# Looking up three blocks of a DLRM tower: small tables, ids and constants laid out over all 128 partitions

## The diff under test

The six small tables come as one packed array `hot` of 1024 rows each (24 zero rows at the end), so that each partition holds 8 rows; tables, copied ids and one-hots take 128 partitions instead of 125. Two tables come with one DMA. Identity, `ones` and `hot_row` become one array `consts`, loaded on ScalarE's queue; `ids` come laid out by partition. The copied ids lie in six slots of `rows` instead of `z` and `w1_sb`, so GpSimd waits for the comparisons before it gathers into those slots; block 2's tables lie in `h2`. The weights go out after all ids and tables, and `w1` no longer waits for the look-ups. Transposes of the blocks from 8 on stand 2 tiles ahead instead of 4. The place of block 2's look-up in TensorE's order is the same in both kernels.

```diff
-def lead(k):
-    return 2 if k < 8 else 4
+ID_SLOTS = [0, 1, 2, 8, 9, 10]
+LEAD = 2
...
-    PE_AHEAD[FIRST[_k] - lead(_k)].append(("transpose", _k))
+    PE_AHEAD[FIRST[_k] - LEAD].append(("transpose", _k))
...
+        consts_sb = sb("consts_sb", [P, P + 2 * GROUP + HC])
...
-        hot_table = [h1[:, n, :] for n in range(4)] + [w1_sb[:, n, :] for n in range(2)]
-        hot_id = [z[:, n, :].bitcast(i32) for n in range(4)] + [w1_sb[:, 2 + n, :].bitcast(i32) for n in range(2)]
+        hot_tables_sb = [h1[:, 0:2, :], h1[:, 2:4, :], h2[:]]
+        hot_id = [rows[:, s, :, :, :].rearrange("p t a d -> p (t a d)").bitcast(i32) for s in ID_SLOTS]
...
-            def load_table(n):
-                sp.dma_start(hot_id[n][0:HP, :], hot_ids[n:n + 1, :].broadcast_to([HP, B])).then_inc(hot_ids_in[n], 16)
-                sp.dma_start(hot_table[n][0:HP, :],
-                             tables[order[n]].rearrange("(p c) d -> p (c d)", c=HC)).then_inc(table_in[n], 16)
+            def load_ids(n):
+                sp.dma_start(hot_id[n], hot_ids[n:n + 1, :].broadcast_to([P, B])).then_inc(hot_ids_in[n], 16)
+            def load_tables(k):
+                sp.dma_start(hot_tables_sb[k], hot[:, 2 * k:2 * k + 2, :]).then_inc(tables_in[k], 16)
...
-            for n in range(4):
-                load_table(n)
-            load_weights(0)
-            for n in range(4, HOT):
-                load_table(n)
-            load_weights(1)
-            sp.dma_start(ident_sb[:], ident).then_inc(consts_in, 16)
-            sp.dma_start(ones_sb[:], ones).then_inc(consts_in, 16)
+            for k in range(HOT_BLOCKS):
+                load_ids(2 * k)
+                if k == 0:
+                    load_tables(k)
+                load_ids(2 * k + 1)
+                if k > 0:
+                    load_tables(k)
+            for n in range(2):
+                load_weights(n)
...
-            sp.wait_ge(hot_used, HC * HOT_BLOCKS)
             sp.dma_start(w1_sb[:], w1.rearrange("(q p) n -> p q n", p=P)).then_inc(mlp_in, 16)
...
             for k in range(HOT_BLOCKS, NK):
+                if k % ROW_SLOTS in ID_SLOTS and k < HOT_BLOCKS + ROW_SLOTS:
+                    pool.wait_ge(hot_one_done, 2 * HC * (ID_SLOTS.index(k % ROW_SLOTS) // 2 + 1))
...
-            act.dma_start(idx[:], ids.rearrange("(t p) f -> p t f", p=P)).then_inc(ids_in, 16)
-            act.dma_start(hot_row_sb[:], hot_row).then_inc(hot_row_in, 16)
+            act.dma_start(idx[:], ids).then_inc(ids_in, 16)
+            act.dma_start(consts_sb[:], consts).then_inc(consts_in, 16)
...
-                        if c == 0:
-                            pe.wait_ge(table_in[n], 16)
+                        if c == 0 and side == 0:
+                            pe.wait_ge(tables_in[k], 16)
```

More of the change, by code:

```diff
@@ L39 @@
 HC = 8
-HP = HOT_ROWS // HC
+ID_SLOTS = [0, 1, 2, 8, 9, 10]
 GROUPS, GROUP = 4, P // 4
@@ L84, with tower @@
 for _k in range(HOT_BLOCKS, NK):
-    PE_AHEAD[FIRST[_k] - lead(_k)].append(("transpose", _k))
-    ACT_AHEAD[FIRST[_k] - lead(_k)].append(("whole", _k))
+    PE_AHEAD[FIRST[_k] - LEAD].append(("transpose", _k))
+    ACT_AHEAD[FIRST[_k] - LEAD].append(("whole", _k))
     if _k % 2 == 1:
-        ACT_AHEAD[FIRST[_k] - lead(_k)].append(("mixed", _k // 2))
+        ACT_AHEAD[FIRST[_k] - LEAD].append(("mixed", _k // 2))
 for _q, _m in enumerate(BANK_FULL):
     ACT_AHEAD[_m + 1].append(("bank", _q))
-def tower(nc, order, ids, hot_ids, hot_row, tables, kp, w1, b1, w2, b2, w3, dense_t, ident, ones, dense_sel, out):
+def tower(nc, order, ids, hot_ids, hot, tables, kp, w1, b1, w2, b2, w3, dense_t, consts, dense_sel, out):
     f32, i32 = mybir.dt.float32, mybir.dt.int32
@@ L107, in tower @@
         rows = sb("rows", [P, ROW_SLOTS, BT, 2, D])
-        ident_sb = sb("ident_sb", [P, P])
-        ones_sb = sb("ones_sb", [P, 2 * GROUP])
+        consts_sb = sb("consts_sb", [P, P + 2 * GROUP + HC])
         dense_sel_sb = sb("dense_sel_sb", [DENSE, GROUPS, GROUP])
@@ L124, in tower @@
         y = sb("y", [1, B])
-        hot_row_sb = sb("hot_row_sb", [P, HC])
-        hot_table = [h1[:, n, :] for n in range(4)] + [w1_sb[:, n, :] for n in range(2)]
-        hot_id = [z[:, n, :].bitcast(i32) for n in range(4)] + [w1_sb[:, 2 + n, :].bitcast(i32) for n in range(2)]
+        ident_sb, ones_sb = consts_sb[:, 0:P], consts_sb[:, P:P + 2 * GROUP]
+        hot_row_sb = consts_sb[:, P + 2 * GROUP:]
+        hot_tables_sb = [h1[:, 0:2, :], h1[:, 2:4, :], h2[:]]
+        hot_id = [rows[:, s, :, :, :].rearrange("p t a d -> p (t a d)").bitcast(i32) for s in ID_SLOTS]
         hot_one = prod[:, 4:8, :, :]
@@ L139, in tower @@
         ids_in = sem("ids_in")
-        hot_row_in = sem("hot_row_in")
         consts_in = sem("consts_in")
+        dense_in = sem("dense_in")
         mlp_in = sem("mlp_in")
@@ L145, in tower @@
         hot_ids_in = [sem(f"hot_ids_in_{n}") for n in range(HOT)]
-        table_in = [sem(f"table_in_{n}") for n in range(HOT)]
+        tables_in = [sem(f"tables_in_{k}") for k in range(HOT_BLOCKS)]
         y_zero = sem("y_zero")
@@ L180, in load_weights @@
                              kp[:, first * P:stop * P]).then_inc(weights_in[n], 16)
-            for n in range(4):
-                load_table(n)
-            load_weights(0)
-            for n in range(4, HOT):
-                load_table(n)
-            load_weights(1)
-            sp.dma_start(ident_sb[:], ident).then_inc(consts_in, 16)
-            sp.dma_start(ones_sb[:], ones).then_inc(consts_in, 16)
-            sp.dma_start(dense_sel_sb[:], dense_sel).then_inc(consts_in, 16)
-            sp.dma_start(dense_sb[:], dense_t).then_inc(consts_in, 16)
+            for k in range(HOT_BLOCKS):
[7 more added lines that the diff above has]
+                load_weights(n)
+            sp.dma_start(dense_sel_sb[:], dense_sel).then_inc(dense_in, 16)
+            sp.dma_start(dense_sb[:], dense_t).then_inc(dense_in, 16)
             for n in range(2, len(CHUNKS) - 1):
                 load_weights(n)
-            sp.wait_ge(hot_used, HC * HOT_BLOCKS)
             sp.dma_start(w1_sb[:], w1.rearrange("(q p) n -> p q n", p=P)).then_inc(mlp_in, 16)
@@ L276, in look_up @@
                         if at == 0 and side == 0:
-                            dve.wait_ge(hot_row_in, 16)
+                            dve.wait_ge(consts_in, 16)
                         if c == 0:
                             dve.wait_ge(hot_ids_in[2 * k + side], 16)
-                        nc.vector.tensor_scalar(hot_one[0:HP, at % 4, side, :], hot_id[2 * k + side][0:HP, :],
-                                                hot_row_sb[0:HP, c:c + 1], None,
+                        nc.vector.tensor_scalar(hot_one[:, at % 4, side, :], hot_id[2 * k + side],
+                                                hot_row_sb[:, c:c + 1], None,
                                                 ALU.is_equal).then_inc(hot_one_done, 1)
@@ L310, in look_up @@
                     for side in range(2):
-                        n = 2 * k + side
-                        if c == 0:
-                            pe.wait_ge(table_in[n], 16)
+                        if c == 0 and side == 0:
+                            pe.wait_ge(tables_in[k], 16)
                         pe.wait_ge(hot_one_done, 2 * at + side + 1)
                         last = nc.tensor.matmul(whole_bank(k)[side * D:(side + 1) * D, :],
-                                                hot_table[n][0:HP, c * D:(c + 1) * D],
-                                                hot_one[0:HP, at % 4, side, :], start=c == 0, stop=c == HC - 1)
+                                                hot_tables_sb[k][:, side, c * D:(c + 1) * D],
+                                                hot_one[:, at % 4, side, :], start=c == 0, stop=c == HC - 1)
                     last.then_inc(hot_used, 1)
@@ L321, in transpose_fields @@
                 if k == HOT_BLOCKS:
-                    pe.wait_ge(consts_in, 4 * 16)
+                    pe.wait_ge(consts_in, 16)
                 pe.wait_ge(gathered[k], 2 * BT * 16)
@@ L327, in transpose_fields @@
                                                rows[:, k % ROW_SLOTS, t, :, :].rearrange("p a d -> p (a d)"),
-                                               ident_sb[:])
+                                               ident_sb)
                 last.then_inc(turned, 1)
@@ L355, in sum_units @@
                     if u == BANK_UNITS * (BANKS - 1):
+                        pe.wait_ge(dense_in, 2 * 16)
                         for q in range(GROUPS):
@@ L459 @@
     order = field_order([given[f"tbl_{c}"].shape[0] for c in range(F)])
+    hot = np.zeros((P * HC, HOT, D), np.float32)
+    for n in range(HOT):
+        hot[:HOT_ROWS, n] = given[f"tbl_{order[n]}"]
     arrays = {
-        "ids": given["ids"],
+        "ids": np.ascontiguousarray(given["ids"].reshape(BT, P, F).transpose(1, 0, 2)),
         "hot_ids": np.ascontiguousarray(given["ids"][:, order[:HOT]].T),
```

(10 more changed lines are left out.)

## The computation

```python
e = jnp.stack([tbl_0[ids[:, 0]], ..., tbl_31[ids[:, 31]]], axis=1)      # 512 x 32 x 64
row, col = np.triu_indices(32, k=1)
z = jnp.einsum('bni,oni,bno->bn', e[:, row], kernel, e[:, col])         # 512 x 496
h = jnp.concatenate([z, dense_ctx], axis=1)                             # 512 x 512
h = jnp.maximum(h @ W_top1 + b_top1, 0.0)                               # 512 x 512
h = jnp.maximum(h @ W_top2 + b_top2, 0.0)                               # 512 x 256
y = h @ W_top3                                                          # 512 x 1
```

## Baseline

| what | value |
|---|---|
| time, median of 3 runs | 250.57 us |
| time of the profiled execution | 250.84 us |
| its span in the trace | 249.0 us |
| TensorE matmul busy | 233.5 us (94%) |
| VectorE busy | 165.3 us (66%) |
| GpSimd busy | 100.9 us (41%) |
| ScalarE busy | 36.1 us (15%) |
| bytes moved | 16.85 MB |
| L341 multiply, L360 sums, TensorE | 119.9 us, 59.9 us |
| L315 look-ups, TensorE (96 records) | 18.9 + 8.2 us |

### One profiled run, no edit

The page is one execution under the profiler, slowest core; times in us unless marked ns, Lnnn a source line. Parts: engine busy times, 40 slices in busy tenths (PEclk is TensorE's granted clock), DMA queues, the critical chain, the costliest instruction groups (busy, mean ns, idle before and its releaser), DMA issues.

```text
span 249.0 us, 2990 instructions
## 1 busy us (share of the span) xinstructions
PE 233.5 (94%) x1200; PEld 81.8 (33%) x1200; DVE 165.3 (66%) x185; ACT 36.1 (15%) x53; POOL 100.9 (41%) x108
## 2 busy tenths in 40 slices
PE   0399888999999999999999999999999999999996
PEld 0023223333333333333333433333333333333441
DVE  0459565977777677879788777888778688860000
ACT  2000222440040014000400101300000400000133
POOL 0678777777777777777777300000000000000000
PEclk9999999999999999999999999999999999999999
DMA  2445999994111111111111000000000000000000
GB/s 64 161 140 175 246 326 388 388 336 126 29 26 26 29 26 26 29 26 26 27 29 26 18 3 0 0 0 3 0 0 3 0 0 0 3 0 0 0 1 0
DMA packets 9863, 16.85 MB, mean 68 GB/s; under 512 B 3325, under 2 KB 3981, under 8 KB 9850
## 3 DMA queue, kind: packets, MB, share of 16 engines
q1 hardware_dynamic: 5850, 13.18, 15.6%
q0 software_dynamic: 3328, 3.41, 6.3%
q10 hardware_dynamic: 672, 0.07, 0.2%
HBM read 16.65 MB, written 0.00 MB: 67 GB/s over the span
## 4 chain that ended last, share of the span: by engine, by line
PE 85%; DMA 7%; SPq 7%; ACT 0%; issue 0%
PE u_ps L341 46%; PE z_ps L360 23%; DMA w_sb<-in_tbl 7%; PE u_ps L368 6%; SPq L173 3%; SPq L174 3%; PE t_ps L326 3%; PE t_ps L315 3%; PE u_ps L400 3%; PE t_ps L406 1%; PE z_ps L357 0%; ACT e_pair L230 0%; ACT y L264 0%; SPq L179 0%
## 5 line engine op out<-in xcount | busy, mean ns | idle before, releaser
L302 DVE TENSOR_TENSOR prod<-u_ps,e_pair 128x1024 f32<-128x1024 f32 x112 | 130.1, 1217 | 35.0 <-PE u_ps L341 32.0
L341 PE MATMUL u_ps<-e_pair,w 64*128 64x512 f32 x496 | 119.9, 605 | 0.8 <-ACT e_pair L230 0.8
L212 POOL DMA_INDIRECT rows<-in_tbl,idx x104 | 100.7, 968 | 38.6 <-issue 31.4
L341 PEld LDWEIGHTS u_ps<-e_pair,w 64*128 64x128 f32 x496 | 46.3, 186 | 66.0 <-issue 43.1
L360 PE MATMUL z_ps<-prod,ones_sb 128*32 128x512 f32 x496 | 59.9, 599 | 0.1
L315 PE MATMUL u_ps<-prod,h 125*64 125x512 f32 x64 | 18.9, 712 | 10.7 <-DVE prod L280 8.7
L360 PEld LDWEIGHTS z_ps<-prod,ones_sb 128*32 128x32 f32 x496 | 13.0, 109 | 42.3 <-issue 23.3
L230 ACT COPY e_pair<-t_ps 128x512 f32<-128x512 f32 x14 | 8.2, 585 | 122.2 <-PE t_ps L326 113.3
L280 DVE TENSOR_SCALAR prod<-z,hot_row_sb 125x512 f32<-125x512 int32 x32 | 14.0, 496 | 12.4 <-DMA hot_row_sb<-in_hot_row 7.2
L368 PE MATMUL u_ps<-z,w_sb 128*128 128x512 f32 x32 | 14.3, 599 | 0.0
L315 PEld LDWEIGHTS u_ps<-prod,h 125*64 125x64 f32 x64 | 5.4, 162 | 23.3 <-DMA h<-in_tbl 12.4
(11 more groups left out here) (20 smaller groups left out, 28.2 us busy)
## 6 DMA issues: line engine op xcount, KB each, us to landing
w<-in_kp SPq DMA_DIRECT2D x15, 512.0 KB, 17.2
rows<-in_tbl,idx POOLq DMA_INDIRECT x104, 2.4
w_sb<-in_w SPq DMA_DIRECT2D x1, 1024.0 KB
z<-in_hot_ids SPq DMA_DIRECT2D x4, 250.0 KB
h<-in_tbl SPq DMA_DIRECT2D x4, 250.0 KB
w<-in_kp SPq DMA_DIRECT2D x2, 256.0 KB, 14.0
w_sb<-in_w SPq DMA_DIRECT2D x1, 512.0 KB
w_sb<-in_hot_ids SPq DMA_DIRECT2D x2, 250.0 KB
```

Of the source, the lines that this page charges most:

```text
L212: nc.gpsimd.indirect_dma_start(out=rows[:, k % ROW_SLOTS, t, c % 2, :], out_offset=None, in_=tables[order[c]], in_offset=bass.IndirectOffs ...
L302: nc.vector.tensor_tensor(made, have, e_pair[:, j:j + 1, :].broadcast_to([P, 2, B]), ALU.mult).then_inc(prod_done, 1)
L341: last = nc.tensor.matmul(u_ps[:, m % U_SLOTS, side, :], w[own, m, :], e_pair[own, c // 2, :], start=True, stop=True)
```

## On the chip

The edit saved 3.0% of the run time.

The changed kernel takes 243.23 us (median of 4 runs, 242.94 to 244.18) where the kernel before took 250.52 us beside it: ratio 0.9697, 95% interval 0.9663 to 0.9731. The profiled execution took 244.18 us, the slowest of the four; its span is 242.3 us, 6.7 us under the 249.0 us of before. The medians stand 7.3 us apart.

The account below looks back on a forecast made before the run. TensorE was taken to bound the kernel from the first transposes at 42.16 us on; an earlier start (6.2 us) and block 2 without waiting (1.5 us) gave 7.7 us, or 242.9 us. Predicted: 242.8 us, between 239.8 and 246.2 us.

Parts of the forecast that it names:

- The cause: Loads of ids and tables: 125 partitions move at 141 GB/s, 128 expected at full rate, some 300 GB/s estimated.
- TensorE goes through blocks 0 and 1 earlier: Look-ups of blocks 0 and 1: TensorE runs without a gap from about 6.5 us, 6.2 us before 12.68 us.
- block 2 does not wait for its ids and tables: Look-ups of block 2: 32 records take 7.6 us instead of 9.1 us, another 1.5 us.
- stream of tiles and MLP: TensorE from the first transposes at 42.16 us on: nothing of that stream is made shorter.
- The same 16.95 us: Blocks 0 and 1 on TensorE: their look-ups take 16.95 us as before, only starting earlier.
- The slower outcome: Gathers: earlier weights slow them to 1.58 us each, block 7 lands 15 us later, time about 258 us; chance 0.03.

## Looking back

### Why the prediction was right

**The cause.** The prediction said that ids and tables are late because their transfers over 125 partitions move at 141 GB/s with a DMA share of 0.41, and that over 128 partitions they come at full rate, so that TensorE starts its stream earlier. That is what made the kernel faster: with the 128 partitions put alone into the kernel before, it took 242.28 us, as little as the whole change (243.23 us; before, 250.5 to 250.9 us), and with 125 partitions put back into the changed kernel it took 258.95 us. The prediction did not say why 125 partitions are slow, and its 0.41 counts the gathers too. The load queue's packets filled 29 to 32% of the engines' time between 6 and 9 us with 125 partitions, and 97 to 103% with 128. The Trainium skill, "DMA: Bandwidth & Descriptors", section "Why a DMA increments its semaphore by 16 and not by 1", states that such a transfer runs on the largest number of engines up to 16 that divides the slowest dimension of both its source and its destination: 5 for 125, 16 for 128. By that rule the share with 125 is, as an estimate, 5/16 or 31%; the trace agrees with 31.9% in the kernel before. For 120 the rule gives 15. With 120 partitions in the changed kernel, and 40 rows of each table left out, the runs show a fast kernel (244.25 us), but 0.78 MB in 3 us instead of 1.21 MB, which 15 of 16 does not explain.

**The sum.** It was worked out as a shift of the point at which TensorE begins its long stream of tiles, and the terms came out thus:

| term | predicted | in the two traces |
|---|---|---|
| TensorE goes through blocks 0 and 1 earlier | 6.2 us | 5.3 us (end at 24.31 instead of 29.63 us) |
| block 2 does not wait for its ids and tables | 1.5 us | 2.0 us (7.04 us instead of 9.08 us) |
| stream of tiles and MLP | 0 | 0.65 us lost (205.30 instead of 204.65 us) |
| together | 7.7 us | 6.7 us of span; 7.3 us between the medians |

The total came out closer than its terms: the first was 0.9 us too large, the second 0.5 us too small, and the third was left at nothing. The 6.7 us are those of the profiled execution, the slowest of the four.

**The first term was sized too high.** TensorE was put at 6.5 us and began at 7.36 us. The loads did come about as fast as estimated (1.18 MB moved by 6.3 us), but the last array that the first comparison needs, the constants, landed at 6.70 us, and behind it stand 0.50 us of comparison and 0.14 us of hand-over. The change makes that array 100 KB, where only 4 KB of it, `hot_row`, are wanted at first: with the 128 partitions put alone into the kernel before, which loads `hot_row` by itself, it landed at 5.91 us and TensorE began at 6.78 us.

**"The same 16.95 us" for blocks 0 and 1 was partly luck.** It was 16.94 us, but 15.76 us with the 128 partitions alone, 15.94 us with 120 partitions and 17.16 us with the old lead of the transposes, the three other runs in which these 64 records ran without a gap. At the start the look-ups run at half pace, 0.85 us instead of 0.43 us per matmul, and that stretch has a different length each time: it ended at about 13 us in the changed kernel, 10 us with the 128 partitions alone and 12 us with 120. So a start of TensorE 1 us earlier need not be 1 us won: with 120 partitions it began at 8.37 instead of 7.36 us and ended blocks 0 and 1 at the same 24.31 us.

**The stream was called unchanged, and it is 0.65 us longer.** Transposes 2 tiles ahead instead of 4, from block 8 on, fall more often into the middle of a burst (eight times in the chain instead of four): a burst of 16 multiplies costs 3.63 us there, two halves of 8 with a transpose between them 2 x 1.92 us. With the lead alone put back into the changed kernel the stretch was 204.66 us again. The time did not show it (243.25 us).

**The slower outcome did not come about.** It was that the weights, sent earlier, slow the gathers to 1.58 us each until TensorE waits 15 us for block 7. No wait of TensorE for a gather is in the trace after: while the DMA share was 1.02 to 1.06, a gather still started every 1.25 to 1.58 us, and the first one moved from 7.67 to 5.50 us because the gather ids, too, came earlier. Its 15 us were also too many: 40 gathers at 1.58 us from 7.67 us end at 70.9 us, and some 2.4 us later they have landed (the median before), about 10 us behind the 63.23 us at which block 7 is transposed in the trace after. What can go wrong with that order is another thing: with 125 partitions put back into the changed kernel the first weights, behind the slow tables in one queue, landed at 35.92 us, TensorE stood for 6.70 us, and its granted clock fell to 0.50.

### What to carry to other kernels

When a loading phase shows a DMA share that stays at a low fixed level while the queue is never empty, look at the partition count of its transfers before their order: here 128 instead of 125, with a little padding, was the whole gain. What stands first in a shared queue sets when everything behind it lands: the order that did no visible harm with fast transfers left TensorE standing for 6.70 us with slow ones. In the first microseconds it may pay to load by itself the small thing that the first instruction waits for; that is argued from 5.91 against 6.70 us in two kernels that differ in more than this, and no run tested it alone.

### What was not expected of the hardware

The clock row of the profile does not show the slow beginning. In every kernel here the first look-ups run at half pace: in the kernel before, the weight loads of one look-up matmul (two records) and the next stand 0.85 us apart up to 18.7 us and 0.43 us behind it, while the granted clock reads 1.00 throughout. With 125 partitions in the changed kernel the same 0.85 us, in the look-ups of block 2, go with a granted clock of 0.50, the 1.2 GHz level. Whether the clock was at that level at the start as well, no view shows.

Weight loads of the kernel before (PEld), across that step:

```profile
17.86 0.24 PEld L315 LDWEIGHTS u_ps<-prod,h 125*64 125x64 f32 x2 [0.62 <-issue]
18.71 0.17 PEld L315 LDWEIGHTS u_ps<-prod,h 125*64 125x64 f32 x2 [0.62 <-DVE prod L280]
19.18 0.14 PEld L315 LDWEIGHTS u_ps<-prod,h 125*64 125x64 f32 x2 [0.29 <-issue]
19.61 0.14 PEld L315 LDWEIGHTS u_ps<-prod,h 125*64 125x64 f32 x2 [0.29 <-issue]
```

And with 125 partitions in the changed kernel, in block 2:

```profile
40.59 0.24 PEld L318 LDWEIGHTS t_ps<-prod,h 125*64 125x64 f32 x2 [0.62 <-issue]
41.44 0.24 PEld L318 LDWEIGHTS t_ps<-prod,h 125*64 125x64 f32 x2 [0.62 <-issue]
```

Transfers over 120 partitions keep the queue's share at 100% and yet move a third less from 6 to 9 us (0.78 MB) than those over 128 in the changed kernel (1.21 MB). Nothing run here says why.
